# Root-mean-square norms on ScalarE and VectorE in place of a power on GpSimd, in a fused attention and expert kernel

**Profiler page.** One profiled execution on the slowest core, in us unless ns is written; L12 is line 12 of the kernel. 1 busy time (PEld: TensorE's weight loads), 2 busy tenths in 40 slices (PEclk: granted clock), 3 DMA queues, 4 the chain that ended last, 5 costly groups with the idle time before them and its releaser, 6 DMA issues.

```text
span 1477.0 us, 42876 instructions
## 1 busy us (share of the span) xinstructions
PE 1311.0 (89%) x15407; PEld 1220.0 (83%) x15408; DVE 1135.2 (77%) x2075; ACT 995.7 (67%) x3191; POOL 969.2 (66%) x925
## 2 busy tenths in 40 slices
PE   5747999999999999999999999999999999999910
PEld 5737999889998999898988999899989998899800
DVE  7695777877787777877787778877787777877778
ACT  4655777677776777776776777677777778677600
POOL 6307777777777777776777776777777777776500
PEclk8978999999999999999999999999999999999955
DMA  9601111111021011111110012111111012011099
GB/s 301 227 1 61 30 36 64 58 36 36 28 89 36 30 34 64 53 36 36 60 60 32 28 36 88 32 36 36 60 57 36 32 60 64 26 36 36 23 323 366
DMA packets 68557, 102.66 MB, mean 70 GB/s; under 512 B 7593, under 2 KB 50097, under 8 KB 68529
## 3 DMA queue, kind: packets, MB, share of 16 engines
q1 hardware_dynamic: 47536, 60.33, 12.0%
q0 software_dynamic: 12288, 33.57, 7.3%
q10 hardware_dynamic: 8704, 8.39, 1.6%
HBM read 68.71 MB, written 33.55 MB: 69 GB/s over the span
## 4 chain that ended last, share of the span: by engine, by line
PE 62%; DVE 16%; issue 10%; DMA 4%; POOL 3%; ACT 3%; DVEq 1%; SPq 1%; POOLq 0%; ACTq 0%
PE ffn_ps L1098 18%; PE hidden_ps L1046 17%; PE attn_ps L946 10%; PE scores_ps L1126 4%; PE scores_ps L1105 3%; DVE hl L739 3%; DMA out_dram<-raw 3%; ACT scratch L565 3%; PE scores_ps L1038 2%; PE scores_ps L1113 2%; DVE v L724 2%; PE hidden_ps L1032 1%; DVE xTl L697 1%; DVE scratch L766 1%; DVE xTh L696 1%
## 5 line engine op out<-in xcount | busy, mean ns | idle before, releaser
L400 POOL TENSOR_TENSOR rms<-rms,minus_half 128x32 f32<-128x32 f32 x64 | 349.4, 5460 | 5.3
L565 ACT ACTIVATE scratch<-scores_ps,nmax 128x64 f32<-128x64 f32 x1024 | 303.8, 350 | 66.7 <-DVE nmax L819 66.6
L1046 PE MATMUL hidden_ps<-gTh,w1h 128*128 128x256 f32 x1024 | 309.7, 302 | 1.5 <-issue 1.5
L1098 PE MATMUL ffn_ps<-w2h,hh 128*128 128x256 f32 x1024 | 289.7, 283 | 1.6 <-DVE w2l L733 1.6
L1046 PE MATMUL hidden_ps<-gTl,w1h 128*128 128x256 f32 x1024 | 287.1, 280 | 0.0
L1046 PE MATMUL hidden_ps<-gTh,w1l 128*128 128x256 f32 x1024 | 286.6, 280 | 0.0
L1098 PE MATMUL ffn_ps<-w2h,hl 128*128 128x256 f32 x1024 | 284.0, 277 | 0.0
L1098 PE MATMUL ffn_ps<-w2l,hh 128*128 128x256 f32 x1024 | 283.9, 277 | 0.0
L565 ACT ACTIVATION_READ_ACCUMULATOR scratch<-scores_ps,nmax 128x1 f32 x1024 | 249.6, 244 | 0.0
L541 ACT ACTIVATE hf<-hidden_ps 128x512 f32<-128x512 f32 x256 | 153.0, 598 | 130.0 <-PE hidden_ps L1046 123.4
L1046 PEld LDWEIGHTS hidden_ps<-gTh,w1h 128*128 128x128 f32 x1024 | 193.5, 189 | 14.4 <-issue 14.4
(11 more groups left out here) (179 smaller groups left out, 3003.3 us busy)
## 6 DMA issues: line engine op xcount, KB each, us to landing
raw<-in_L_ffn_W_dram SPq DMA_DIRECT2D x32, 512.0 KB, 4.0
xn_all<-in_L_attn_x_dram SPq DMA_DIRECT2D x16, 512.0 KB, 8.9
normed_rows<-xn_all SPq DMA_DIRECT2D x16, 512.0 KB, 7.2
xres<-in_L_attn_x_dram SPq DMA_DIRECT2D x64, 128.0 KB, 2.1
side<-expert_rows SPq DMA_DIRECT2D x16, 512.0 KB, 5.7
out_dram<-raw ACTq DMA_DIRECT2D x32, 256.0 KB, 6.0
hf<-expert_rows SPq DMA_DIRECT2D x8, 512.0 KB, 5.7
xy<-expert_rows SPq DMA_DIRECT2D x8, 512.0 KB, 5.7
```

The lines of the kernel that those rows point to most:

```text
L400: step(nc.gpsimd.tensor_tensor(rms[:, :], rms[:, :], minus_half[:, :].to_broadcast([P, 2 * H]), ALU.pow), base)
L565: ex = nc.scalar.activation(e_sb[:, jj * DC + ag % DC, ag // DC, :], S[:, jj, ag * P:ag * P + WIN], ACT.Exp, bias=nmax[:, u:u + 1], accum_ ...
L1046: return MM(HB[:, q % 2, (f % 2) * UNIT:(f % 2 + 1) * UNIT], (w1h, w1l, w1h)[k][:, c, f * P:(f + 1) * P], (gTh, gTh, gTl)[k][:, c, :], sta ...
L1098: last = MM(FM[:, n * D:(n + 1) * D], h[:, c, rows], w[:, c, :], start=(c == 0 and k == 0), stop=(c == FCH - 1 and k == 2))
```

**Timings so far.**

| | before |
|---|---|
| median of 3 runs | 1480.43 us (1477.64 to 1482.52) |
| profiled execution, its own time | 1478.82 us |
| its span | 1477.0 us |
| TensorE matmul busy | 1311.0 us (89%) |
| VectorE busy | 1135.2 us (77%) |
| ScalarE busy | 995.7 us (67%) |
| GpSimd busy | 969.2 us (66%) |
| mean granted clock of TensorE | 0.958 |

**Task.**

```python
def _rmsnorm(t, w):
    return t * jax.lax.rsqrt(jnp.mean(t * t, axis=-1, keepdims=True) + eps) * w
q = _rmsnorm(q, qn_w)          # 16 heads of 16 elements
k = _rmsnorm(k, kn_w)
scores = jnp.einsum('bhqd,bhkd->bhqk', q, k) / jnp.sqrt(jnp.float32(D))
invalid = (col > row) | (row - col >= W)      # W = 64
...
out = softmax(...) @ v;  out @ wo + bo
# experts: the two best of 8 for each row, sorted by expert, cut into 8 equal chunks
h = jax.nn.gelu(jnp.einsum('ecd,edf->ecf', chunks, W1), approximate=False)
eo = jnp.einsum('ecf,efd->ecd', h, W2)
```

**Change tried.** The inverse norm (mean square + eps) to the power -0.5 is computed as exp(-0.5 ln(mean square + eps)) on ScalarE, between the tenth and the eleventh of the sixteen exponentials of the softmax, and refined by one Newton step in three operations on VectorE, which come before the eviction of the second expert product. GpSimd keeps the product with q and k, and takes over `split` of blocks 1 and 3. The one-element exponential that loaded the table is replaced by a named load of a table set.

```diff
@@ gpsimd
-            def rms_norm(t, base):
-                wait("ss_ready", t + 1)
-                step(nc.gpsimd.tensor_scalar(rms[:, :], ss[:, :], 1.0 / DH, RMS_EPS, ALU.mult, ALU.add), base)
-                step(nc.gpsimd.tensor_tensor(rms[:, :], rms[:, :], minus_half[:, :].to_broadcast([P, 2 * H]),
-                                             ALU.pow), base)
+            def rms_norm(t):
                 pool.wait_ge(s["qw_ready"], t + 1)
+                pool.wait_ge(s["rms_ready"], t + 1)
+            def split_odd(u, q):
+                pool.wait_ge(s["h_evicted"], u * 4 + q + 3)
+                nc.gpsimd.tensor_tensor(hl[:, 2 * q:2 * q + 2, :], hf[:, q % 2, :].rearrange("p (n r) -> p n r", n=2),
+                                        f32(hh[:, 2 * q:2 * q + 2, :]), ALU.subtract).then_inc(s["odd_split"], 1)
...
                 expert_rows(i)
+                if ahead >= 1:
+                    split_odd(i + 1, 1)
+                    split_odd(i + 1, 3)
@@ scalar
             def gelu(u, q):
                 act.wait_ge(s["h_ps"], u * 4 + q + 1)
-                act.wait_ge(s["h_split"], u * 4 + q + 1)
+                act.wait_ge(s[("even_split", "odd_split")[q % 2]], u * 2 + q // 2 + 1)
...
+            def root_start(t):
+                act.wait_ge(s["ss_ready"], t + 1)
+                nc.scalar.activation(log_ms[:, :], ss[:, :], ACT.Ln, bias=eps[:, :], scale=1.0 / DH).then_inc(s["log_ready"], 1)
+                act.wait_ge(s["log_ready"], t + 1)
+                nc.scalar.activation(rms[:, :], log_ms[:, :], ACT.Exp, scale=-0.5).then_inc(s["root_begun"], 1)
...
                 for u in range(NU):
+                    if u == ROOT_AT and ahead:
+                        root_start(t + 1)
...
-                nc.scalar.activation(warm[:, :], minus_half[:, :], ACT.Exp)
+                nc.scalar.preload_act_table_set("natural_log_exp_and_others")
@@ vector
+            def half_squares(t):
+                dve.wait_ge(s["ss_ready"], t + 1)
+                V.tensor_scalar(half_ms[:, :], ss[:, :], 0.5 / DH, 0.5 * RMS_EPS, ALU.mult, ALU.add).then_inc(s["half_ready"], 1)
+
+            def refine_root(t):
+                dve.wait_ge(s["half_ready"], t + 1)
+                dve.wait_ge(s["root_begun"], t + 1)
+                step(V.tensor_tensor(root_t[:, :], half_ms[:, :], rms[:, :], ALU.mult), cur[0])
+                step(V.tensor_tensor(root_t[:, :], root_t[:, :], rms[:, :], ALU.mult), cur[0])
+                V.scalar_tensor_tensor(rms[:, :], root_t[:, :], 1.5, rms[:, :], ALU.subtract, ALU.mult).then_inc(s["rms_ready"], 1)
...
                     square_sums(i + 1)
+                    half_squares(i + 1)
+                    refine_root(i + 1)
                 expert_evicted(i)
...
                     split(i + 1, 0)
                 attention_rows(i)
-                if ahead >= 1:
-                    split(i + 1, 1)
                 attention_lo(i)
...
                     weights_lo(e + 1, 3)
-                if ahead >= 1:
-                    split(i + 1, 3)
```

More of the change, by code:

```diff
@@ L52, in attention_and_experts @@
     NEG = -1.0e30
+    ROOT_AT = 10
     xt = x.rearrange("b t d -> (b t) d").rearrange("(n p) d -> p n d", p=P)
@@ L98, in attention_and_experts @@
         rms = sb("rms", [P, 2 * H])
+        log_ms = sb("log_ms", [P, 2 * H])
+        half_ms = sb("half_ms", [P, 2 * H])
+        root_t = sb("root_t", [P, 2 * H])
+        eps = sb("eps", [P, 1])
         qz = sb("qz", [P, DC, 2, 2, WIN])
@@ L199, in attention_and_experts @@
             sel_ready prefix_ps ends_ready ends_ps ends_built ends_mm perm_built perm_scaled perm_mm order_ready xn_written
-            gap_ready gap_exp wtop_ready xs_ready xT_ps xT_ready qk_ps qk_biased sq_ready ss_ready qw_ready
+            gap_ready gap_exp wtop_ready xs_ready xT_ps xT_ready qk_ps qk_biased sq_ready ss_ready log_ready half_ready root_begun rms_ready qw_ready
             qkn_ready v_ps v_ready qkT_ps khalo_ready q_kept k_kept s_ps merged max_ready
             exp_done pT_ps pT_low pT_high rlw_ready l_ps l_kept pv_ps at_ready aTh_ready aT_ready o_ps acc_done xres_loaded
-            xres_ready xg_loaded gT_ps gTh_ready gT_ready h_ps h_evicted h_split y_ps y_evicted y_stored
+            xres_ready xg_loaded gT_ps gTh_ready gT_ready h_ps h_evicted even_split odd_split y_ps y_evicted y_stored
             toks_ready y_free gathered0 gathered1 gathered2 gathered3 combined stored0 stored1 stored2
@@ L332, in _ @@
             nc.gpsimd.memset(minus_half[:, :], -0.5)
+            nc.gpsimd.memset(eps[:, :], RMS_EPS)
             step(nc.gpsimd.memset(ident[:, :], 0.0))
@@ L431, in _ @@
             next_toks(1)
-            rms_norm(0, base0)
+            rms_norm(0)
+            split_odd(0, 1)
+            split_odd(0, 3)
             wait("gT_ps", 1)
             gather(1)
-            base0 += 2
             def expert_rows(u):
@@ L454, in keys_and_x, with turn @@
                 nc.gpsimd.tensor_tensor(xres[:, :], xres[:, :], bo_b[:, :], ALU.add).then_inc(s["xres_ready"], 1)
-            def turn(i, base, ahead=2):
+            def turn(i, ahead=2):
                 steps[0] = 0
@@ L467, in turn @@
                 if ahead >= 1:
-                    rms_norm(i + 1, base)
+                    rms_norm(i + 1)
                 if ahead >= 2:
@@ L471, in turn @@
                 expert_rows(i)
-            turn(0, base0)
+                if ahead >= 1:
+                    split_odd(i + 1, 1)
+                    split_odd(i + 1, 3)
+            turn(0)
             with pool.Fori(1, NT - 2) as i:
[L475 to L478, removed]
+                turn(i)
+            turn(NT - 2, ahead=1)
+            turn(NT - 1, ahead=0)
         @block.scalar
@@ L550, in _ @@
                 copy(which_unit[b % 3], which_unit[b % 3], scale=twop[:, b // 8:b // 8 + 1]).then_inc(s["perm_scaled"], 1)
+            def root_start(t):
[3 more added lines that the diff above has]
+                nc.scalar.activation(rms[:, :], log_ms[:, :], ACT.Exp, scale=-0.5).then_inc(s["root_begun"], 1)
             act.wait_ge(s["gap_ready"], 1)
+            nc.scalar.preload_act_table_set("natural_log_exp_and_others")
             nc.scalar.activation(gap_e, gap, ACT.Exp).then_inc(s["gap_exp"], 1)
             rows_hi(0)
+            root_start(0)
             weights_hi(0, 2)
@@ L560, in _, with exponentials @@
             gelu(0, 3)
-            def exponentials(t):
+            def exponentials(t, ahead):
                 act.wait_ge(s["max_ready"], t + 1)
                 for u in range(NU):
+                    if u == ROOT_AT and ahead:
+                        root_start(t + 1)
                     jj, ag = u // 4, u % 4
@@ L581, in turn @@
                     weights_hi(e + 1, 1)
-                nc.scalar.activation(warm[:, :], minus_half[:, :], ACT.Exp)
+                nc.scalar.preload_act_table_set("natural_log_exp_and_others")
                 if ahead:
                     rows_hi(i + 1)
-                exponentials(i)
+                exponentials(i, ahead)
                 if ahead:
@@ L622, in step @@
                 dve.wait_ge(s["dve_step"], base + steps[0])
-            start(dve, "h_split", 2)
+            start(dve, "even_split")
+            start(dve, "odd_split")
             start(dve, "acc_done")
@@ L739, in split @@
                 V.tensor_tensor(hl[:, 2 * q:2 * q + 2, :], hf[:, q % 2, :].rearrange("p (n r) -> p n r", n=2),
-                                f32(hh[:, 2 * q:2 * q + 2, :]), ALU.subtract).then_inc(s["h_split"], 1)
+                                f32(hh[:, 2 * q:2 * q + 2, :]), ALU.subtract).then_inc(s["even_split"], 1)
             steps[0] = 0
@@ L793, in _ @@
             square_sums(0)
+            half_squares(0)
             rows_lo(0)
+            refine_root(0)
             dve.wait_ge(s["gap_exp"], 1)
@@ L801, in _ @@
             split(0, 0)
-            split(0, 1)
             keep_k(0)
             split(0, 2)
-            split(0, 3)
             hi_lo_x(1)
             base += steps[0]
-            PER = 1 + 1 + 1 + 1
+            PER = 1 + 1 + 1 + 1 + 1 + 1
             blocks = S[:, :, :].rearrange("p j (u k) -> p (j u) k", k=P)
@@ L1094, in expert_pair @@
                         if n == 0 and c % 2 == 0:
-                            pe.wait_ge(s["h_split"], u * 4 + (c // 2 + 3))
+                            pe.wait_ge(s[("even_split", "odd_split")[c // 2 % 2]], u * 2 + (c // 4 + 2))
                         rows = slice(n * P, (n + 1) * P)
```

**Outcome.** Change in run time: +3.9%.

| | before | after |
|---|---|---|
| median, runs | 1481.40 us, 4 (1477.64 to 1482.52) | 1539.24 us, 4 (1537.75 to 1540.39) |
| ratio to before, 95% interval | | 1.0393 (1.0375 to 1.0410) |
| profiled execution, own time / span | 1478.82 / 1477.0 us | 1537.75 / 1536.0 us |
| TensorE matmul busy | 1311.0 us (89%) | 1328.0 us (86%) |
| VectorE busy | 1135.2 us | 1159.2 us |

A forecast was written before the change was run, and what follows sets the result against it. TensorE was taken to bound the loop of 64 turns. From 1480.4 us, less 13 (waits for `xs`), less 3 (last rounding off VectorE), plus 14 (Newton steps), it forecast about 1479 us, range 1463 to 1494 us.

The forecast's parts named there:

- the two splits: On GpSimd: the roundings moved there from VectorE, about 1.05 us each, were to fit into its idle time.
- The length of a split on GpSimd: Each rounding on GpSimd was put at about 1.05 us, as its other product of 128x512.
- The waits for GpSimd at the changes of expert: TensorE's waits at the transposes of `xs`, 13.3 us in 8 waits, also at the start: nearly all should go.
- Three microseconds from taking the last split off VectorE: In turns after a change of expert, shifting the last rounding off VectorE should gain about 3 us.
- The Newton chain: Three small VectorE steps before an eviction, moving it 0.35 to 0.4 us: about 0.25 us per ordinary turn, 14 us.
- The longer row of exponentials: On ScalarE, the row grows by 0.5 us, which was to hide behind the first hidden product.
- The rival named as the strongest: Slower ScalarE-VectorE semaphore steps end the Newton chain later: 0.6 us per ordinary turn, about 1497 us; slower by over 0.3%: 0.30.

**Why the prediction was wrong.**

**The main cause.** The prediction said that the two splits (each writes the low part of one block of the hidden layer) fit into the idle time of GpSimd, and it put their effect on VectorE at nothing. They do fit, and that was the wrong test: this is the step that failed. GpSimd's split of block 1 reads SBUF while VectorE's sum of the two halves of the attention rows, which has both inputs in SBUF, should run. The sum ends only after GpSimd is done: it takes 1.45 us instead of 0.46 us, in the middle of the chain from the attention product to the output projection. TensorE then waits for the low part of the attention rows 53.3 us in 64 turns, where it waited 2.2 us before, and the kernel takes 1539.2 us instead of 1481.4. With the split of block 1 back on VectorE the kernel took 1486.6 us instead of 1539.2 us; with the split left on GpSimd but held back until that chain is over it took 1484.0 us. So it is not the work of GpSimd that costs, nor its lateness, but which operation it runs beside.

The page of the Trainium skill titled "SBUF — State Buffer", section "Who interferes with whom", has this rule: a VectorE instruction with two SBUF inputs contends with a GpSimd instruction that reads SBUF, not with one that only writes it, and the one that comes second is blocked until the first is done. On reading against writing this case agrees: in the slot of the split a memset of 0.53 us left the sum at 0.42 us, and a copy of 0.61 us stretched it to 0.86 us. An operation of VectorE with one of its two inputs in PSUM, 1.21 us, kept its time beside GpSimd's product of 1.07 us in the kernel after. On being blocked for the whole of the other instruction it does not always agree. In the kernel before, GpSimd's power has both inputs in SBUF too, and VectorE's split, also with two SBUF inputs, starts inside it and takes its usual time:

```profile
760.36 5.46 POOL L400 TENSOR_TENSOR rms<-rms,minus_half 128x32 f32<-128x32 f32 x1
```

```profile
763.23 0.68 DVE L739 TENSOR_TENSOR hl<-hf,hh 128x512 fp32r<-128x512 f32 x1
```

The split ends at 763.91, the power at 765.82. In 63 of the 64 turns such a split starts inside the power, and none of these takes over 0.69 us. So the change took away an operation of 5.46 us that held up nothing and put one of 1.28 us there that did. Why the power is harmless was not tried; it reads 32 elements of each partition, the split 512 twice.

**The hold-up was to be seen in the trace before.** In a turn after a change of expert VectorE's split, 0.68 us elsewhere, took 1.22 us beside GpSimd's addition to the residual row:

```profile
775.30 1.22 DVE L739 TENSOR_TENSOR hl<-hf,hh 128x512 fp32r<-128x512 f32 x1
```

```profile
774.28 1.69 POOL L454 TENSOR_TENSOR xres<-xres,bo_b 128x256 f32<-128x256 f32 x1
```

It starts inside GpSimd's operation, which ends at 775.97, and ends at 776.52. A turn earlier it went the other way: GpSimd's product with q and k took 1.47 us instead of 1.06 us when it started 0.13 us behind a split on VectorE. The minimum and maximum of a group, 677 and 1554 ns for that split, ask for this look; its mean, 718 ns, hides it. The longest, 1.55 us, starts 0.05 us behind GpSimd's product of 1.06 us.

**The length of a split on GpSimd.** Predicted about 1.05 us, from GpSimd's product of the same size; it takes 1.28 us. Why it is longer was not tried.

**The waits for GpSimd at the changes of expert.** Predicted to go nearly wholly, 13 us; they did, from 13.3 us to none.

**Three microseconds from taking the last split off VectorE.** This gain did not come. With only the new norms the kernel took 1484.5 us; with the split of block 3 on GpSimd besides, 1486.6 us. TensorE waits less for the exponentials (4.1 us instead of 11.2 us), but more for the low part of the second weights (8.1 us instead of 1.4 us): the gain is there, and nearly all of it is given back. For once at a change of expert VectorE's subtraction of the weights, also with two SBUF inputs, meets that split:

```profile
803.14 3.38 DVE L765 TENSOR_TENSOR w2l<-raw,w2h 128x1024 fp32r<-128x1024 f32 x2
```

```profile
803.02 1.27 POOL L433 TENSOR_TENSOR hl<-hf,hh 128x512 fp32r<-128x512 f32 x1 [5.63 <-ACT hh L552]
```

It is the same hold-up in a second place: the pair takes 3.38 us, against 2.44 us at a change of expert in the kernel before.

**The Newton chain.** Predicted to move the eviction of the second expert product by 0.35 to 0.4 us and to cost 0.25 us in each ordinary turn, 14 us in all. In ordinary turns TensorE never waits for it. The chain's last step begins at 707.33, and the eviction begins at 707.44, 0.04 us after the end of the product that it waits for; in the kernel before it began 0.03 us after it. The three steps stand 0.22 to 0.23 us apart, not 0.28 us. The product itself takes 0.14 us longer than before and hides that much of the chain, which is luck. With the old product the eviction would start some 0.15 us late (an estimate from these figures), against the 0.12 us by which the copies of the inverse sums end ahead of TensorE. After:

```profile
701.79 5.61 PE ffn_ps L1128 x48
```

Before:

```profile
695.01 5.46 PE ffn_ps L1098 x48
```

With the new norms alone, TensorE waits for the inverse sums 3.7 us in 15 turns: 0.2 us in each of 14 turns around the changes of expert, and 0.4 us in the last turn, where it waited before too. So a cost of the chain shows only there. The longer row of exponentials, predicted to hide, likewise costs only around the changes of expert, 3.4 us in all. The rival named as the strongest, that this chain costs 0.6 us in every turn and gives 1497 us, fell with it: the new norms alone give 1484.5 us.

**What was left out.** Four small tensors, put in the middle of the SBUF layout, move all behind them by 388 bytes. Alone they cost 5.4 us (1486.96 us against 1481.57 us), and TensorE's second expert product goes from 5.47 to 5.61 us. How addresses reach the spacing of matmuls stays open. The new norms with these tensors take 1.0026 of the time before (1.0013 to 1.0038), the tensors alone 1.0035 (1.0020 to 1.0051): the intervals overlap, so that no gain of the norms is shown. The waits say why it can only be small: 13.3 us won, and some 10 us given back at three others (inverse sums + 3.7, `aTl` + 3.3, exponentials + 3.4).

**The sum as it turned out**, in waits of TensorE: + 51 (the sum held up) + 6 (weights held up) + 3 (inverse sums) - 13 (`xs`) - 5 (exponentials), and + 17 of matmul busy time (1328.0 less 1311.0), together 59 us. The span grew by 59 us. The other waits changed by under 2 us in sum. Of the 17 us of busy time, 13 come with the four tensors alone (1324.1 less 1311.0).

**What to carry to other kernels.**

Before work goes to an idle GpSimd, lay its new slot over VectorE's timeline: what counts is not only whether GpSimd has time, but whether VectorE runs an operation with two SBUF inputs there while GpSimd reads large tiles from SBUF, and whether that operation of VectorE is on the path of the end. If it is, a single wait can put the GpSimd operation behind it (here 55 us back for one line). And where a group's longest instruction takes twice its median, look at what ran beside that one before you price a move.

**What the runs showed of the hardware.**

- A VectorE sum of 128x256 with both inputs in SBUF, 0.42 us alone, took 1.45 us beside a GpSimd subtraction of 1.28 us, 0.86 us beside a GpSimd copy of 0.61 us, and 0.42 us beside a GpSimd memset of 0.53 us. In the first two it ended 0.27 to 0.29 us after GpSimd.
- A VectorE subtraction of 128x512 with both inputs in SBUF kept its 0.68 us when it started inside a GpSimd power of 128x32, 5.46 us long, with both inputs in SBUF.
- The same subtraction of 128x512 (two float32 inputs, fp32r output) takes 0.68 us on VectorE and 1.28 us on GpSimd.
- Moving tensors in SBUF by 388 bytes changed the time of 48 matmul steps from 5.47 to 5.60 or 5.61 us, with a granted clock of 1.00 in both.
